# Other PSUM banks, and another order, for the last segment sums of a graph attention kernel

## The chip, the cores and the metric

The kernel runs on one core of a Trainium2 chip. The metric is device time in microseconds (us); shown is the median of three runs. A profiled execution has a time of its own, and its span is the time from the first to the last instruction.

## The reference, cut to what matters

There are 50,000 nodes with 96 features and 25,000 edges, sorted by `dst`; attention has 8 heads of 12 features.

```python
h = jnp.maximum(_layernorm(x), 0.0)
Q, K, V = h @ Wq + bq, h @ Wk + bk, h @ Wv + bv        # (N, 8, 12) each
E = edge_attr @ We + be
score = K[src] * Q[dst] / sqrt(12) * E
score = exp(clip(score.sum(-1, keepdims=True), -5.0, 5.0))
wV = segment_sum(V[src] * score, dst, num_segments=N)
Z = segment_sum(score, dst, num_segments=N)
out = x + (wV / (Z + 1e-06)).reshape(N, 96)
```

## The kernel before, in words

The edges are cut into 196 tiles of 128. Tile `t` is worked on with a partner from the other half of the list: pair `j` holds tiles `2j` and `2j+1`, the first from the lower half of the edges and the second from the upper half. There are `PR` = 98 pairs. Everything is float32 and written for raw engines with semaphores; each engine runs its own list of stages in a fixed order, staggered over the pairs.

For a pair, GpSimd (POOL) gathers the rows `x[src]` and `x[dst]` by indirect DMA. VectorE (DVE) takes their moments, ScalarE (ACT) normalises them into `hb` (line 330). TensorE (PE) turns the rows and the edge attributes into PSUM banks 0 and 1 (`transposes`, line 397), ACT copies them out (`turn`, line 339, semaphore `t_ok`), and PE projects them into two banks (`project`, line 406): banks 2 and 3 for even pairs, 4 and 5 for odd ones. ACT copies and scales the queries (line 345), DVE multiplies (541, 546), adds per head (551) and clips (558), ACT takes the exponential (`scores`, 350), and DVE forms the messages (562, `msg_ok`). A message tile has 104 columns, 96 of sums and 8 of weights.

The segment sum of a pair goes over two windows of 384 output rows, one for each tile of the pair. PE multiplies a tile's messages by a one-hot matrix of 128 edges by 384 rows, in three pieces of 128 rows: six products per pair, plus two with a `carry` matrix, which bring in the part of the previous tile that ends in this window's first row (`sums`, lines 410 to 434). The six pieces lie in banks 6 and 7, three quarters of a bank each; this is `acc`, and every pair uses it. Behind `acc_ok`, ACT copies the weights' sums (`z_up`, 368), DVE inverts them (`z_inverse`, 579), scales the sums in place (`means`, 583) and adds them to the rows of `x` that were fetched for the window (`finish`, 590, `rows_ok`). The sync engine (SP) then stores the two windows (line 259). Neighbouring windows of one side overlap in rows, so the store of a pair waits until that of the pair before has landed (`stored[k]`).

The last pair is special. Its two windows also take the shares of older tiles, so each of its six pieces is a sum of three products (lines 421 to 426): tiles `LAST[0]` for the first window and `LAST[1]` for the second, with the one-hot matrices `hotf`, which DVE makes early in the loop (`last_ok`). One piece is summed over its three tiles before the next begins.

PE's order of stages is `transposes(i+2)`, `project(i+1)`, `sums(i-1)` (lines 449 to 452). DVE's is, for step `i`: `times_q(i)`, `messages(i-1)`, `z_inverse(i-2)`, `times_e(i)`, `means(i-2)`, `finish(i-2)`, `head_sums(i)`, `clips(i)`, `onehots(i)`, moments of a later pair, with the small steps of the variance between them. ACT's is `z_up(i-2)`, `turn(i+2)`, `onehots1(i+1)`, `queries(i+1)`, `scores(i)`, `relu(i+3)`. Since `acc` has one place, `sums(j)` waits for `rows_ok` of pair `j-1` (line 418). After the last edges a branch (lines 454 on) is taken only for inputs that the windows can't hold.

Of the kernel before, what the change touches and what calls it, by code (L numbers as in the profile page):

```python
# [5 lines left out]
def gnn_edge_attention(nc, x, src, dst, edge_attr, wq, bq, wk, bk, we, be, wv, bv, out):  # L6
# [8 lines left out]
    ALU = mybir.AluOpType  # L15
# [30 lines left out]
    with ctx:  # L46
        def sb(name, shape, dt=f32):
            return ctx.enter_context(nc.sbuf_tensor(name, shape, dt))
# [63 lines left out]
        nodei = sb("nodei", [P, FN], i32)  # L112
        node = sb("node", [P, FN])
        left = sb("left", [P, TILES])
        zero = sb("zero", [P, C])
        fhot = [sb(f"fhot{b}", [P, FG, FN]) for b in range(2)]
        fx = sb("fx", [FN, D])
        fz = sb("fz", [FN, 2, H])
# [1 line left out]
        fo = sb("fo", [FN, D])  # L120


        ps = ctx.enter_context(nc.psum_tensor("ps", [P, 8, 512], f32))
        acc = ps[:, 6:8, :].rearrange("p b (q c) -> p (b q) c", c=P)[:, 0:2 * S, 0:C]

        def ps_p(b, lo, hi):
            return ps[:, 2 + 2 * b:4 + 2 * b, lo:hi]
# [65 lines left out]
        def need(eng, s, value):  # L193
            if value > 0:
                eng.wait_ge(s, value)
# [11 lines left out]
            return a[bass.ds(start, W), :].rearrange("(p s) d -> p (s d)", s=S)  # L207


        LAST = ((2 * PR - 4, 2 * PR - 2, 1), (2 * PR - 5, 2 * PR - 3, 2 * PR - 1))  # L210

        @block.sync
        def _(sp):
# [99 lines left out]
        @block.scalar  # L313
        def _(act):
            def spread(g):
                b = g % 2
                act.wait_ge(stat_ok, g + 1)
                nc.scalar.activation(lnv[:, b, :], dvar[:, b, :], ACT.Ln, bias=eps[:, :],
                                     scale=1.0 / D).then_inc(ln_ok, 1)
                act.wait_ge(ln_ok, g + 1)  # L320
                nc.scalar.activation(rst0[:, b, :], lnv[:, b, :], ACT.Exp, scale=-0.5).then_inc(rst0_ok, 1)

            def relu(j, half):
                b = j // 2 % 2
                if half == 0:
                    act.wait_ge(norm_ok, j // 2 + 1)
                    need(act, turned, j - 1)
                for k in range(2):
                    n = 4 * (j % 2) + 2 * half + k
                    last = nc.scalar.activation(hb[:, j % 2, 2 * half + k, :], (xs, xd)[half][:, j % RING, k, :],  # L330
                                                ACT.Relu, bias=nmr[:, b, n:n + 1], scale=rstd[:, b, n:n + 1])
                if half == 1:
                    last.then_inc(h_ok, 1)

            def turn(j):
                b = j % 2
                act.wait_ge(turned, j + 1)
                need(act, proj_ok, j - 1)
                nc.scalar.activation(tT[0:D, b, :, :], ps[0:D, 0:2, 0:3 * P], ACT.Copy).then_inc(t_ok, 1)  # L339

            def queries(j):
                b = j % 2
                act.wait_ge(proj_ok, j + 1)
                need(act, kq_ok, j - 1)
                nc.scalar.activation(qs[:, b, :, :], ps_p(b, 2 * D, 3 * D), ACT.Copy,
                                     scale=float(HD) ** -0.5).then_inc(q_ok, 1)

            def scores(j):
                act.wait_ge(clip_ok, j + 1)
                nc.scalar.activation(msgs[:, 2 * j:2 * j + 2, D:C], clip[:, j % 2, :, :], ACT.Exp).then_inc(exp_ok, 1)  # L350

            def onehots1(j):

                if j == 0:
                    act.wait_ge(drel_ok, 1)
                if j == PR - 1:
                    return
                nc.scalar.activation(gap1[:, j % 2, :], woff[:, :], ACT.Abs,  # L358
                                     bias=ndrel[:, 2 * j + 1:2 * j + 2]).then_inc(gap1_ok, 1)
                act.wait_ge(gap1_ok, j + 1)  # L360
                need(act, acc_ok, j - 2)
                nc.scalar.activation(hot1[:, j % 3, :], gap1[:, j % 2, :], ACT.Relu, bias=1.0,  # L362
                                     scale=-1.0).then_inc(onehot1_ok, 1)

            def z_up(j):
                act.wait_ge(acc_ok, j + 1)
                need(act, zinv_ok, j)
                nc.scalar.activation(zeps[:, :, :], acc[:, :, D:C], ACT.Copy, bias=1e-6).then_inc(zeps_ok, 1)  # L368

            for j, k in ((0, 0), (1, 0), (1, 1)):  # L370
                for side, a in enumerate((src, dst)):
                    lo = (k * PR + j) * P
                    act.dma_start(idx0[:, side, k, j:j + 1], a[lo:lo + P].unsqueeze(1)).then_inc(idx0_in[j], 16)
            nc.scalar.preload_act_table_set("natural_log_exp_and_others")
            act.wait_ge(blank, 2)
            for i in range(-4, PR + 2):
                at(z_up, i - 2)
                at(turn, i + 2)
                at(onehots1, i + 1)
                at(queries, i + 1)  # L380
                at(scores, i)
                at(lambda j: relu(j, 0), i + 3)
                at(lambda j: relu(j, 1), i + 3)
                group(spread, i + 4)

        @block.tensor
        def _(pe):
# [12 lines left out]
            def project(j):  # L400
# [6 lines left out]
                                                w_all[:, lo:hi], start=True, stop=True)  # L407
                last.then_inc(proj_ok, 1)

            def sums(j):  # L410
                b = j % 2
                pe.wait_ge(msg_ok, j + 1)
                if j < PR - 1:
                    pe.wait_ge(onehot_ok, j + 1)
                    pe.wait_ge(onehot1_ok, j + 1)
                else:
                    pe.wait_ge(last_ok, 1)
                need(pe, rows_ok, j)
                for k in range(2):
                    for s in range(S):  # L420
                        to = acc[:, S * k + s, :]
                        if j == PR - 1:
                            for n, t in enumerate(LAST[k]):
                                last = nc.tensor.matmul(to, hotf[:, 3 * k + n, s * P:(s + 1) * P], msgs[:, t, :],  # L424
                                                        start=n == 0, stop=n == 2)
                            continue
                        goes_on = s == 0 and j > 0
                        which = hot[:, b, :] if k == 0 else hot1[:, j % 3, :]
                        last = nc.tensor.matmul(to, which[:, s * P:(s + 1) * P], msgs[:, 2 * j + k, :],  # L429
                                                start=True, stop=not goes_on)  # L430
                        if goes_on:
                            last = nc.tensor.matmul(to, carry[:, b, k, :], msgs[:, 2 * j - 2 + k, :],  # L432
                                                    start=False, stop=True)
                last.then_inc(acc_ok, 1)
# [21 lines left out]
            with pe.If(unfit != 0):  # L456
                pe.sem_inc(hot_free, 2)
                fsum = ps[0:FN, 0, 0:C]
                with pe.Fori(0, FTILES) as n:
                    pe.wait_ge(facc_free, n + 1)  # L460
                    nc.tensor.matmul(fsum, ones[:, 0:FN], zero[:, :], start=True, stop=False)
                    with pe.Fori(0, TILES // (2 * FG)) as g:
                        for b in range(2):
                            pe.wait_ge(hot_ok, n * (TILES // FG) + g * 2 + b + 1)
                            for u in range(FG):
                                last = nc.tensor.matmul(fsum, fhot[b][:, u, :],
                                                        msgs[:, bass.ds(g * (2 * FG) + (b * FG + u), 1), :],
                                                        start=False, stop=False)
                            last.then_inc(hot_free, 1)
                    nc.tensor.matmul(fsum, ones[:, 0:FN], zero[:, :], start=False, stop=True).then_inc(facc_ok, 1)  # L470

        @block.vector
        def _(dve):
# [8 lines left out]
            def by_head(a):  # L482
                return a.rearrange("p k (h d) -> p k h d", d=HD)

            def wide(a):
                return a.unsqueeze(3).to_broadcast([P, a.shape[1], H, HD])
# [93 lines left out]

            def means(j):
                dve.wait_ge(zinv_ok, j + 1)
                V.tensor_tensor(by_head(acc[:, :, 0:D]), by_head(acc[:, :, 0:D]), wide(zinv[:, :, :]),  # L583
                                ALU.mult).then_inc(mean_ok, 1)

            def finish(j):
                dve.wait_ge(mean_ok, j + 1)
                dve.wait_ge(xw_in[j % XW], (j // XW + 1) * 32)
                slot = xw[:, j % XW, :, :].rearrange("p k (s d) -> p (k s) d", s=S)
                V.tensor_tensor(slot, acc[:, :, 0:D], slot, ALU.add).then_inc(rows_ok, 1)  # L590

            def work(i):
                at(times_q, i)
# [152 lines left out]
```

## Time and profile before

| what | value |
|---|---|
| median of three runs | 540.98 us (538.93 to 541.73) |
| the profiled execution's own time | 542.78 us |
| its span | 541.0 us |
| mean granted TensorE clock over the span | 0.973 |

```profile
PE 456.2 (84%) x3356; PEld 421.5 (78%) x3356; DVE 462.2 (85%) x1869; ACT 398.4 (74%) x1077; POOL 374.7 (69%) x403
PEclk9999999999999999999999979999999998999986
```

The first line gives each engine's busy time, its share of the span and its instructions; PEld is the loading of weights, which runs beside the products. The second line is the clock that TensorE was granted, in tenths of full speed, in 40 equal slices of the span. A float32 product leaves two records of each kind, so a count of 16 stands for eight products.

### The profile page before, as it was taken

The page shows a single profiled execution, that of the slowest core. Times are in us where ns is not written, and L with a number is a line of the kernel's source. Part 1 is how long each engine was busy: PE and PEld are TensorE (multiplying, and loading weights), DVE is VectorE, ACT ScalarE, POOL GpSimd, SP SyncE. Part 2 cuts the span into 40 slices and gives each one's busy share as a digit, 9 for nine tenths or more (in the row PEclk, how much of TensorE's full clock was granted, in tenths as well). Part 3 has the DMA queues.
Part 4 walks back from the last instruction along what each step waited for, and adds up shares of the span by engine and source line. Part 5 has one row for each costly group of instructions (what it writes and reads, how often), then busy time and mean ns, then how long its engine had stood idle before and what let it go on. Part 6 is the DMA issues. An engine that isn't in the chain of part 4 may idle for free.

```text
span 541.0 us, 12786 instructions
## 1 busy us (share of the span) xinstructions
PE 456.2 (84%) x3356; PEld 421.5 (78%) x3356; DVE 462.2 (85%) x1869; ACT 398.4 (74%) x1077; POOL 374.7 (69%) x403
## 2 busy tenths in 40 slices
PE   1279998988989988989989798999898898999954
PEld 0269888888878877878888698888887887888854
DVE  6556999999988988988999779999998997999761
ACT  0367888887877887877888768888888886888710
POOL 6777777777777777777777777777777777775000
PEclk9999999999999999999999979999999998999986
DMA  4733765758557576675575745756757566665311
GB/s 103 185 77 84 217 165 162 221 156 208 170 151 213 159 188 166 171 198 155 168 213 161 208 126 165 214 169 165 211 162 211 152 166 179 170 164 155 107 56 33
DMA packets 96586, 87.90 MB, mean 162 GB/s; under 512 B 39676, under 2 KB 90242, under 8 KB 96514
## 3 DMA queue, kind: packets, MB, share of 16 engines
q1 hardware_dynamic: 83106, 67.78, 43.2%
q0 software_dynamic: 12544, 19.29, 15.5%
q8 instruction: 28, 0.46, 0.4%
q14 instruction: 44, 0.36, 0.2%
q10 hardware_dynamic: 864, 0.00, 0.1%
HBM read 58.12 MB, written 28.90 MB: 161 GB/s over the span
## 4 chain that ended last, share of the span: by engine, by line
POOL 44%; issue 17%; DVE 17%; PE 12%; ACT 6%; DMA 3%; SPq 1%; POOLq 0%; ACTq 0%
POOL xs L308 22%; POOL xd L308 22%; PE ps L429 4%; DVE ps L583 3%; DVE xw L590 3%; ACT hb L330 3%; PE ps L406 3%; DMA xd<-in_x_dram,idx 2%; PE ps L397 2%; DVE zinv L579 2%; DVE stats L494 2%; PE ps L424 1%; PE ps L432 1%; DVE ssum L551 1%; DVE hot L570 1%
## 5 line engine op out<-in xcount | busy, mean ns | idle before, releaser
L308 POOL DMA_INDIRECT xd<-in_x_dram,idx x196 | 187.1, 955 | 59.7 <-issue 59.7
L308 POOL DMA_INDIRECT xs<-in_x_dram,idx x196 | 185.8, 948 | 60.6 <-issue 57.0
L429 PE MATMUL ps<-msgs,hot 128*128 128x104 f32 x1164 | 187.4, 285 | 33.7 <-DVE xw L590 28.8
L429 PEld LDWEIGHTS ps<-msgs,hot 128*128 128x128 f32 x1164 | 157.8, 197 | 46.4 <-issue 46.4
L406 PE MATMUL ps<-w_all,tT 97*128 97x96 f32 (+1 forms) x1176 | 173.4, 299 | 9.9 <-DVE msgs L562 9.7
L406 PEld LDWEIGHTS ps<-w_all,tT 97*128 97x128 f32 x1176 | 165.5, 197 | 14.3 <-issue 12.4
L339 ACT ACTIVATE tT<-ps 96x768 f32<-96x768 f32 x98 | 78.9, 805 | 47.4 <-PE ps L397 46.5
L397 PE MATMUL ps<-ident,hb 128*96 128x128 f32 x392 | 76.8, 292 | 16.7 <-ACT hb L330 11.2
L330 ACT ACTIVATE hb<-xs,nmr,rstd 128x96 f32<-128x96 f32 x196 | 79.5, 453 | 0.8 <-DVE nmr L535 0.8
L330 ACT ACTIVATE hb<-xd,nmr,rstd 128x96 f32<-128x96 f32 x196 | 79.5, 453 | 0.0
L590 DVE TENSOR_TENSOR xw<-ps,xw 128x576 f32<-128x576 f32 x98 | 74.2, 758 | 1.8
L432 PE MATMUL ps<-msgs,carry 128*128 128x104 f32 x384 | 75.8, 280 | 0.0
L583 DVE TENSOR_TENSOR ps<-ps,zinv 128x576 f32<-128x576 f32 x98 | 73.8, 753 | 0.1
L579 DVE RECIPROCAL zinv<-zeps 128x48 f32<-128x48 f32 x98 | 44.3, 452 | 31.0 <-ACT zeps L368 30.1
L397 PEld LDWEIGHTS ps<-ident,hb 128*96 128x96 f32 x392 | 42.2, 131 | 33.1 <-ACT hb L330 27.9
L432 PEld LDWEIGHTS ps<-msgs,carry 128*128 128x128 f32 x384 | 59.6, 196 | 0.0
L494 DVE BATCH_NORM_STATS2 stats<-xs 128x6 f32<-128x96 f32 x196 | 40.5, 249 | 22.0 <-DMA xd<-in_x_dram,idx 21.6
L358 ACT ACTIVATE gap<-woff,ndrel 128x384 f32<-128x384 f32 x97 | 58.5, 603 | 0.0
L397 PE MATMUL ps<-ident,ea 128*96 128x128 f32 x196 | 55.1, 281 | 0.0
L362 ACT ACTIVATE hot<-gap 128x384 f32<-128x384 f32 x97 | 50.7, 523 | 3.1
L570 DVE TENSOR_SCALAR hot<-woff,drel 128x384 f32<-128x384 f32 x97 | 42.3, 436 | 0.0
L494 DVE BATCH_NORM_STATS2 stats<-xd 128x6 f32<-128x96 f32 x196 | 39.4, 243 | 0.0
(89 smaller groups left out, 399.0 us busy)
## 6 DMA issues: line engine op xcount, KB each, us to landing
xw<-in_x_dram SPq DMA_DIRECT2D x196, 144.0 KB
out_dram<-xw SPq DMA_DIRECT2D x196, 144.0 KB
ea<-in_edge_attr_dram SPq DMA_DIRECT2D x27, 336.0 KB
xs<-in_x_dram,idx POOLq DMA_INDIRECT x196
xd<-in_x_dram,idx POOLq DMA_INDIRECT x196
ea<-in_edge_attr_dram SPq DMA_DIRECT2D x1, 288.0 KB
erow<-in_src_dram SPq DMA_DIRECT2D x1, 49.0 KB
erow<-in_dst_dram SPq DMA_DIRECT2D x1, 49.0 KB
```

What stands on the lines that cost most here:

```text
L308: nc.gpsimd.indirect_dma_start(into[:, j % RING, k, :], None, x[:, :], bass.IndirectOffsetOnAxis(ap=which, axis=0),).then_inc(gathered[j % ...
L330: last = nc.scalar.activation(hb[:, j % 2, 2 * half + k, :], (xs, xd)[half][:, j % RING, k, :], ACT.Relu, bias=nmr[:, b, n:n + 1], scale=r ...
L339: nc.scalar.activation(tT[0:D, b, :, :], ps[0:D, 0:2, 0:3 * P], ACT.Copy).then_inc(t_ok, 1)
L358: nc.scalar.activation(gap1[:, j % 2, :], woff[:, :], ACT.Abs, bias=ndrel[:, 2 * j + 1:2 * j + 2]).then_inc(gap1_ok, 1)
L397: last = nc.tensor.transpose(ps[0:D, k, part * P:(part + 1) * P], what, ident[:, :])
L406: last = nc.tensor.matmul(ps[:, 2 + 2 * b + k, lo:hi], tT[:, b, k, part * P:(part + 1) * P], w_all[:, lo:hi], start=True, stop=True)
L429: last = nc.tensor.matmul(to, which[:, s * P:(s + 1) * P], msgs[:, 2 * j + k, :], start=True, stop=not goes_on)
L432: last = nc.tensor.matmul(to, carry[:, b, k, :], msgs[:, 2 * j - 2 + k, :], start=False, stop=True)
L494: last = V.bn_stats(stats[:, b, 4 * (j % 2) + 2 * half + k, :], part[:, j % RING, k, :])
L579: V.reciprocal(zinv[:, :, :], zeps[:, :, :]).then_inc(zinv_ok, 1)
L583: V.tensor_tensor(by_head(acc[:, :, 0:D]), by_head(acc[:, :, 0:D]), wide(zinv[:, :, :]), ALU.mult).then_inc(mean_ok, 1)
L590: V.tensor_tensor(slot, acc[:, :, 0:D], slot, ALU.add).then_inc(rows_ok, 1)
```

## The change: where the last sums go, and in what order

`acc` becomes a function of the pair. Pair `PR-3` uses banks 0 and 1, those of the turned rows; pair `PR-1` uses banks 2 and 3, those of an even pair's projections (`PR` is even); every other pair stays in banks 6 and 7. The waits of `sums` follow. The last pair has a stage of its own: it fills both banks with zeros by a product of 512 columns each, and then adds the shares by age of their tile, those of the newest tiles last. One share that has no rows in two of its three pieces is left out there. `zero` grows from 104 to 512 columns.

```diff
-        zero = sb("zero", [P, C])
+        zero = sb("zero", [P, 4 * P])
-        acc = ps[:, 6:8, :].rearrange("p b (q c) -> p (b q) c", c=P)[:, 0:2 * S, 0:C]
+        def acc(j):
+            lo = {PR - 3: 0, PR - 1: 2 + 2 * (PR % 2)}.get(j, 6)
+            return ps[:, lo:lo + 2, :].rearrange("p b (q c) -> p (b q) c", c=P)[:, 0:2 * S, 0:C]
-        LAST = ((2 * PR - 4, 2 * PR - 2, 1), (2 * PR - 5, 2 * PR - 3, 2 * PR - 1))
+        LAST = ((2 * PR - 4, 1, 2 * PR - 2), (2 * PR - 5, 2 * PR - 3, 2 * PR - 1))
+            def last_sums():
+                pe.wait_ge(msg_ok, PR - 1)
+                pe.wait_ge(last_ok, 1)
+                lo = 2 + 2 * (PR % 2)
+                for b in range(2):
+                    nc.tensor.matmul(ps[:, lo + b, :], ones[:, :], zero[:, :], start=True, stop=False)
+                for n in range(3):
+                    if n == 2:
+                        pe.wait_ge(msg_ok, PR)
+                    for k in range(2):
+                        for s in range(S):
+                            if (k, n) == (0, 1) and s < S - 1:
+                                continue
+                            last = nc.tensor.matmul(acc(PR - 1)[:, S * k + s, :],
+                                                    hotf[:, 3 * k + n, s * P:(s + 1) * P], msgs[:, LAST[k][n], :],
+                                                    start=False, stop=n == 2 and S * k + s in (3, 2 * S - 1))
+                last.then_inc(acc_ok, 1)
             def sums(j):
                 b = j % 2
+                if j == PR - 1:
+                    last_sums()
+                    return
                 pe.wait_ge(msg_ok, j + 1)
-                if j < PR - 1:
-                    pe.wait_ge(onehot_ok, j + 1)
-                    pe.wait_ge(onehot1_ok, j + 1)
+                pe.wait_ge(onehot_ok, j + 1)
+                pe.wait_ge(onehot1_ok, j + 1)
+                if j == PR - 3:
+                    pe.wait_ge(t_ok, PR)
                 else:
-                    pe.wait_ge(last_ok, 1)
-                need(pe, rows_ok, j)
+                    need(pe, rows_ok, j if j < PR - 3 else j - 1)
```

The rest of the diff writes `acc(j)` for `acc` in `sums`, `z_up`, `means` and `finish`, takes the three-tile branch out of `sums`, and cuts `zero` to its first 104 columns in the branch that is not taken.

## Rows read from the trace of the kernel before

**Rows 1.** The page's chain that ended last: shares of the span by engine.
```profile
POOL 44%; issue 17%; DVE 17%; PE 12%; ACT 6%; DMA 3%; SPq 1%; POOLq 0%; ACTq 0%
```

**Rows 2.** The chain in order of time, from 515 us: start, length, work.
```profile
516.34 0.14 issue
...
518.52 0.22 ACT zeps L368
...
526.03 0.14 issue
526.16 7.24 PE ps L424 x36
...
533.42 0.22 ACT zeps L368
...
534.96 0.76 DVE xw L590
```

**Rows 3.** Stretches: length, busy time (instructions) per engine, granted clock, DMA share, GB/s.
```profile
509.40:515.40 6.00, 5.85 (x46) 5.62 (x46) 4.64 (x13) 2.57 (x7) 0.00 (x0) 1.00 0.16 52
515.40:521.00 5.60, 2.07 (x17) 1.86 (x16) 4.46 (x13) 0.76 (x3) 0.00 (x0) 1.00 0.15 53
...
522.00:523.00 1.00, 1.00 (x8) 1.00 (x7) 0.00 (x0) 0.00 (x0) 0.00 (x0) 0.60 0.62 206
...
526.10:532.60 6.50, 6.44 (x31) 6.47 (x32) 0.00 (x0) 0.00 (x0) 0.00 (x0) 0.51 0.13 45
```

**Rows 4.** Timeline of PE, the last projections and sums: start, length, work, idle before.
```profile
513.76 1.70 PE L406 MATMUL ps<-w_all,tT 97*128 97x192 f32 x12
...
516.48 0.44 PE L429 MATMUL ps<-msgs,hot 128*128 128x104 f32 x2 [1.02 <-DVE xw L590]
...
516.98 0.83 PE L429 MATMUL ps<-msgs,hot 128*128 128x104 f32 x6
517.65 0.39 PE L432 MATMUL ps<-msgs,carry 128*128 128x104 f32 x2
...
521.03 0.44 PE L429 MATMUL ps<-msgs,hot 128*128 128x104 f32 x2 [2.55 <-DVE xw L590]
```

**Rows 5.** Timeline of ACT and DVE, 510 to 522 us, columns as in rows 4.
```profile
510.34 0.81 ACT L339 ACTIVATE tT<-ps 96x768 f32<-96x768 f32 x1 [0.72 <-PE ps L397]
512.82 0.35 DVE L562 TENSOR_TENSOR msgs<-ps,msgs 128x192 f32<-128x192 f32 x1
517.38 0.35 DVE L562 TENSOR_TENSOR msgs<-ps,msgs 128x192 f32<-128x192 f32 x1
518.76 0.45 DVE L579 RECIPROCAL zinv<-zeps 128x48 f32<-128x48 f32 x1 [1.04 <-ACT zeps L368]
520.13 0.76 DVE L590 TENSOR_TENSOR xw<-ps,xw 128x576 f32<-128x576 f32 x1
521.39 0.22 ACT L350 ACTIVATE msgs<-clip 128x16 f32<-128x16 f32 x1 [2.66 <-DVE clip L558]
521.64 0.36 DVE L562 TENSOR_TENSOR msgs<-ps,msgs 128x192 f32<-128x192 f32 x1 [0.28 <-ACT msgs L350]
```

**Rows 6.** Timeline of weight loads one by one, in the last projection.
```profile
513.79 0.19 PEld L406 LDWEIGHTS ps<-w_all,tT 97*128 97x128 f32 x1
513.95 0.19 PEld L406 LDWEIGHTS ps<-w_all,tT 97*128 97x128 f32 x1
```

**Rows 7.** Timeline of the first 30 us, columns as in rows 4.
```profile
2.91 0.48 DVE L614 MEMSET carry<- 128x512 f32 x1 [0.15 <-issue]
5.96 0.43 DVE L621 CAST erowf<-erow 98x512 f32<-98x512 int32 x1 [1.41 <-DMA erow<-in_dst_dram]
8.41 1.02 PE L444 MATMUL ps<-dcol,top 128*128 128x196 f32 x2 [0.99 <-DVE dcol L632]
```

**Rows 8.** SP's waits, 500 to 542 us: total us, times, longest us.
```profile
SPq L195 <- DMA out_dram<-xw: 6.0, 4, 3.2
SPq L275 <- DMA out_dram<-xw: 3.7, 1, 3.7
```

More of the change, by code:

```diff
@@ L367, in z_up @@
                 need(act, zinv_ok, j)
-                nc.scalar.activation(zeps[:, :, :], acc[:, :, D:C], ACT.Copy, bias=1e-6).then_inc(zeps_ok, 1)
+                nc.scalar.activation(zeps[:, :, :], acc(j)[:, :, D:C], ACT.Copy, bias=1e-6).then_inc(zeps_ok, 1)
             for j, k in ((0, 0), (1, 0), (1, 1)):
@@ L408, in project @@
                 last.then_inc(proj_ok, 1)
+            def last_sums():
[15 more added lines that the diff above has]
+                last.then_inc(acc_ok, 1)
             def sums(j):
                 b = j % 2
+                if j == PR - 1:
+                    last_sums()
+                    return
                 pe.wait_ge(msg_ok, j + 1)
-                if j < PR - 1:
-                    pe.wait_ge(onehot_ok, j + 1)
-                    pe.wait_ge(onehot1_ok, j + 1)
-                else:
-                    pe.wait_ge(last_ok, 1)
-                need(pe, rows_ok, j)
+                pe.wait_ge(onehot_ok, j + 1)
+                pe.wait_ge(onehot1_ok, j + 1)
+                if j == PR - 3:
+                    pe.wait_ge(t_ok, PR)
+                else:
+                    need(pe, rows_ok, j if j < PR - 3 else j - 1)
                 for k in range(2):
                     for s in range(S):
[L421 to L426, printed above, removed]
+                        to = acc(j)[:, S * k + s, :]
                         goes_on = s == 0 and j > 0
@@ L460, in _ @@
                     pe.wait_ge(facc_free, n + 1)
-                    nc.tensor.matmul(fsum, ones[:, 0:FN], zero[:, :], start=True, stop=False)
+                    nc.tensor.matmul(fsum, ones[:, 0:FN], zero[:, 0:C], start=True, stop=False)
                     with pe.Fori(0, TILES // (2 * FG)) as g:
@@ L469, in _ @@
                             last.then_inc(hot_free, 1)
-                    nc.tensor.matmul(fsum, ones[:, 0:FN], zero[:, :], start=False, stop=True).then_inc(facc_ok, 1)
+                    nc.tensor.matmul(fsum, ones[:, 0:FN], zero[:, 0:C], start=False, stop=True).then_inc(facc_ok, 1)
         @block.vector
@@ L582, in means @@
                 dve.wait_ge(zinv_ok, j + 1)
-                V.tensor_tensor(by_head(acc[:, :, 0:D]), by_head(acc[:, :, 0:D]), wide(zinv[:, :, :]),
+                V.tensor_tensor(by_head(acc(j)[:, :, 0:D]), by_head(acc(j)[:, :, 0:D]), wide(zinv[:, :, :]),
                                 ALU.mult).then_inc(mean_ok, 1)
@@ L589, in finish @@
                 slot = xw[:, j % XW, :, :].rearrange("p k (s d) -> p (k s) d", s=S)
-                V.tensor_tensor(slot, acc[:, :, 0:D], slot, ALU.add).then_inc(rows_ok, 1)
+                V.tensor_tensor(slot, acc(j)[:, :, 0:D], slot, ALU.add).then_inc(rows_ok, 1)
             def work(i):
```

## The prediction, made before the change was run

> **What bounds the kernel now.** I read the page first, then the chain that ended last in order of time, then stretches of the end with their granted clock, then the timelines of the engines there. The page's chain lies on POOL for 44% of the span [rows 1]: that is the gathering in the loop, and the change touches no instruction of the loop before pair 95. (With `PR` = 98 the last three pairs are 95, 96, 97.) So only the end matters. There the chain is one circle passed round several times: PE's sums, ACT's `z_up`, DVE's inverse, `means` and `finish`, and then PE again, which was held by the one `acc`. For pair 97 it reads: sums from 526.16 (7.24 us), `z_up` at 533.42, `finish` at 534.96 for 0.76, ending at 535.72 [rows 2]; the stores and the end of the program fill the rest to 541.0. PE sat idle 1.02 us before the sums of pair 95 and 2.55 before those of 96, both times until `finish` (line 590) [rows 4], and the same wait stands before pair 97, whose sums begin 0.14 us after a `finish` [rows 2]. This idleness has a second price: the clock was 1.00 up to 521, fell within 522 to 523 (mean 0.60), and was 0.51 in the 6.5 us in which most of pair 97's sums ran [rows 3]. PE ran at its lower level, 1.2 GHz instead of 2.4.
>
> **The change part by part.**
>
> *Pair 95 into banks 0 and 1.* Its sums no longer wait for `finish` of pair 94 but for `t_ok` of pair 97, the copy that began at 510.34 and took 0.81 us, long past. Its messages were made at 512.82 [rows 5]. PE is busy with the last projections, 513.76 for 1.70 [rows 4], whose last weights leave the load path a little earlier, so the sums stream in behind at 515.4. A sum stage of eight products takes from its first product at 516.48 to `z_up` at 518.52, 2.04 us [rows 2, 4]; so `z_up` could go at 517.44. DVE however has its own order: `messages` of pair 96 comes first, at 517.38 for 0.35 [rows 5], and the inverse follows at 517.7 instead of 518.76. ACT needs 0.25 us for `z_up` with its handover, and that just fits. What follows on DVE moves by 1.06 us as one block: `finish` of pair 95 from 520.13 to 519.07, the exponential of pair 97 from 521.39 to 520.33, its messages from 521.64 to 520.58, ending at 520.94 [rows 5]. Gain here: 1.06 us, not the 1.1 that PE alone would give.
>
> *Pair 96 stays in banks 6 and 7*, but now waits for `finish` of pair 94, which ended when the chain's piece "issue" began, at 516.34 [rows 2]. What is late next is `msg_ok` of pair 96, at 517.73 [rows 5]. With the 0.14 us that a PE start takes after its release [rows 2] the sums begin at 517.87; behind that wait only these sums and the last ones are queued on PE, and nobody else needs them yet. Products of 104 columns follow at 0.112 us: six records from 516.98 to 517.65 [rows 4]. Sixteen take 1.78, so the next stage streams in at 519.65, and `acc_ok` comes near 519.9. ACT's order puts the exponential of pair 97 (to 520.55) ahead of `z_up` of pair 96, and DVE's puts the messages (to 520.94) ahead of the inverse. From there inverse to end of `finish` takes what it takes now at the end, 535.72 less 533.42 less 0.25 for `z_up`, 2.05 us [rows 2]: pair 96 is done at 523.0, hidden beside the last sums.
>
> *The last sums.* Now they are 18 products in 36 records; then they are 2 + 16, that is 4 records of 512 columns and 32 of 104. The cost of 512 columns in a row isn't in the trace. The nearest rows are the projections of 192 columns, whose weight loads go in step: 513.79 to 513.95, 0.16 us [rows 6], twice 192 columns at 2.4 GHz. By columns a record of 512 takes 0.43 us, the four 1.71. Bounds: no more than a record of 104 each, 0.45 in all, if the width were free; and in proportion to the one pair of 196 columns that stands alone at the beginning, 1.02 us for two [rows 7], 5.3 in all, which holds start and drain too. I take 1.71, nearest to the stream. The 32 others take 3.58. Start and drain that aren't hidden are 2.04 less 1.79, 0.25. In all 5.54 us from 519.65: `z_up` of pair 97 at 525.2. The wait for its messages (`msg_ok` of 97, at 520.94) stands ahead of the last twelve records, which come near 523.6, so it is hidden by 2.7 us. The wait for `last_ok` is long met. `z_up` thus comes 8.2 us earlier than 533.42. Of this 1.1 is the first block, some 3.7 the clock, and the rest the idle time of PE and the two passes round the circle, less 1.3 for the wider fills.
>
> The Trainium skill ("TensorE: Matmul & The Clock Gate", section on the back-to-back issue gap) gives two figures for 512 columns: N ÷ 2.4 GHz plus a small constant (216 ns) for a single gap, and 131 ns in a sustained stream. A float32 record being two passes in the rows, the second would make four records 1.05 us and the time 0.7 us shorter. The weight loads at 0.16 us for 192 columns agree with the first, and I stay with it.
>
> *Zeros of 512 columns.* A fill of 512 columns by DVE took 0.48 us, and DVE later sat idle 1.41 us until the edge rows arrived [rows 7]. The longer `zero` costs some 0.35 us in that idle time, so nothing; without this cover it would be 0.35.
>
> *SP.* No DMA is added. The stores of pairs 95, 96 and 97 can be issued near 519.8, 523.0 and 527.5, gaps of 3.2 and 4.5 us, where each waits for the landing of the one before. Landings held SP 6.0 us in four waits, the longest 3.2, and 3.7 us after the last store [rows 8]. Two issues and a usual landing fit into 3.2 us; a slow one does not (below).
>
> **Sum.** 542.78 of the profiled execution less 8.2 is 534.6, or 532.8 in span. That execution lies 1.8 us above the median of the runs, so for the median 540.98 − 8.2 = 532.8; with two new waits in a stream that I counted at nothing, 533.0.
>
> **The rivals.**
>
> *A: the clock falls anyway.* PE's two idle times are gone, and before 515.4 it was busy 5.85 of 6.00 us at 1.00 [rows 3]. But pair 96 still waits 0.4 us for its messages, and fills may not hold the clock as the rest does. If it falls where it fell now, at 522.2, the remaining 3.0 us of PE double: gain 5.2, time 535.8. If it falls at the start of the fills, 5.3 us double: gain 2.9, time 538.1. The Trainium skill (same page, "A second HAM failure mode: psum-queue depth-cycling") tells of a clock that swings when PE idles briefly between groups as it goes through banks; here such gaps are about 0.1 to 0.4 us, and no row has the clock falling after so little.
>
> *B: stores decide, or the timed runs had less to lose.* If every store took two issues and the longest wait, 0.8 + 3.7 = 4.5 us, then from 516.4 the last store could go at 529.9 instead of 527.5, and the gain is 5.8, time 535.2. If in the timed runs the clock had come back earlier in the last sums than in the profile, their 7.24 us were down to 4.3 and the gain is about 5.3, time 535.7.
>
> *C: no gain, for the clock is low from the beginning.* If PE fell to its lower level at 515.4, pair 95 took to 519.4, pair 96 to 523.5, and the last sums 10.6 us more: `z_up` at 534.3, and the time is 541.9, within noise.
>
> *D: slower.* The same low clock from 515.4, and fills that cost in proportion to the lone record, 5.3 us in place of 3.4: `z_up` at 536.2, 2.8 us later, time 543.8. The point from which it decides is a price of over 5 us for the four fills with the clock low throughout. The lone row [rows 7] is for it; the full clock at 515 and the stream of rows 6 are against.
>
> *E: it doesn't do what it says.* If DVE's order held the sums of pair 96 back to the end of `finish` of 95, as now, the circle would stay closed. Its wait is for `rows_ok` of 94 only, so I give this nothing of its own.
>
> **How the numbers follow.** The forecast has 0.65, A 0.13, B 0.15, C 0.04, D 0.03. A difference below about 0.5% (2.7 us) can't be told from none. The forecast, A and B lie beyond it, though A at its worst stands at its edge, so I put 0.92 on faster, 0.05 on within, 0.03 on slower. The range: the runs before spread from 538.93 to 541.73, so 2 us below the forecast take in that and the cheaper fills: 531.0. Above it reaches over B and the milder A: 536.8.
>
> **What would show it.** In the profile of the changed kernel PE's idle time before the sums of pair 95 is gone, that before 96 is at most 0.5 us, and the fills stand right behind with 0.43 us from one to the next. The clock is 1.00 until `z_up` of pair 97, 9.8 us behind the start of pair 95's sums; the sums of pair 97 take 5.5 us with the fills instead of 7.2 without. `z_up` to the end of the span stays 7.6 us. I am wrong if the clock falls before that, if SP waits for a landing before the last store, or if the stretch before pair 95 has moved by more than a microsecond, which would be the loop's own spread.

## The result, and the profile after

The changed kernel takes 533.87 us (median of 4 runs, 532.77 to 535.25); the kernel before took 541.36 us beside it (4 runs, 538.93 to 542.35). The ratio is 0.987, with a 95% interval of 0.9828 to 0.9911. The forecast was 533.0 with a gain of 8.0 us on its median of 540.98; measured are 7.5 us on these medians, 1.3% of the time. The profiled execution took 534.31 us with a span of 532.4.

The chain that ended last, in order of time, in the profile after (start, length, work):

```profile
517.29 0.26 DVE kq L565
517.55 0.27 DVE msgs L586
517.82 0.04 issue
517.87 0.47 PE ps L453 x2
...
519.45 0.45 PE ps L453 x4
519.90 1.74 PE ps L422 x4
521.64 3.56 PE ps L430 x32
525.20 0.02 issue
525.23 0.22 ACT zeps L374
525.45 0.02 issue
525.47 0.46 DVE zinv L603
525.93 0.02 issue
525.96 0.78 DVE ps L607
526.73 0.02 issue
526.76 0.76 DVE xw L614
```

In [rows 2] the sums of pair 97 stand behind a `finish`. Here none stands between the messages of pair 96 (line 586) and the last `z_up` (line 374): the circle is open, and PE's stream of sums, fills (line 422) and last sums (line 430) is the path. The timeline of PE, ACT and DVE in the same stretch (start, length, work, idle before it):

```profile
510.43 0.81 ACT L345 ACTIVATE tT<-ps 96x768 f32<-96x768 f32 x1 [0.72 <-PE ps L403]
515.39 0.39 PE L453 MATMUL ps<-msgs,hot 128*128 128x104 f32 x2
517.38 0.21 ACT L374 ACTIVATE zeps<-ps 128x48 f32<-128x48 f32 x1 [0.24 <-PE ps L453]
517.73 0.44 DVE L603 RECIPROCAL zinv<-zeps 128x48 f32<-128x48 f32 x1
517.87 0.47 PE L453 MATMUL ps<-msgs,hot 128*128 128x104 f32 x2 [0.52 <-DVE msgs L586]
519.65 0.30 PEld L422 LDWEIGHTS ps<-zero,ones 128*128 128x128 f32 x2
519.74 1.90 PE L422 MATMUL ps<-zero,ones 128*128 128x512 f32 x4
520.19 0.19 PEld L422 LDWEIGHTS ps<-zero,ones 128*128 128x128 f32 x1 [0.24 <-issue]
520.62 0.19 PEld L422 LDWEIGHTS ps<-zero,ones 128*128 128x128 f32 x1 [0.24 <-issue]
521.47 3.71 PE L430 MATMUL ps<-msgs,hotf 128*128 128x104 f32 x32
522.15 0.76 DVE L614 TENSOR_TENSOR xw<-ps,xw 128x576 f32<-128x576 f32 x1
```

Against [rows 4]: the sums of pair 95 begin at 515.39 with nothing ahead of them, where they had waited 1.02 us; those of pair 96 wait 0.52 us for messages, not 2.55 for `finish`; the fills follow without a gap, and the weight loads in them go 0.43 us apart (520.19 to 520.62). `finish` of pair 96 (line 614, at 522.15) runs beside the last sums. The clock, in stretches of the profile after (length, busy time and instructions of PE, PEld, DVE, ACT, POOL, granted clock, DMA share, GB/s):

```profile
515.40:519.70 4.30, 3.78 (x34) 3.61 (x33) 4.20 (x12) 0.76 (x3) 0.00 (x0) 1.00 0.20 69
519.70:521.50 1.80, 1.80 (x7) 0.84 (x7) 1.45 (x6) 0.31 (x2) 0.00 (x0) 1.00 0.39 134
521.50:525.20 3.70, 3.69 (x33) 3.52 (x31) 1.37 (x2) 0.00 (x0) 0.00 (x0) 1.00 0.27 94
```

Where [rows 3] had 0.51 in the last sums, it is 1.00 throughout.

A correction to the description of the kernel: the six pieces of `acc` lie 128 columns apart, so four are in the first of its two banks and two in the second. That matters for experiments 8 and 9 only.

### The profile page after: what moved, and what is told of

Read it like the earlier page. It is cut to its first block, busy times and chain, and to the rows that moved or that the text cites. A ratio compares the mean times of both kernels' runs of the same rounds, so it can differ in the third digit from the quotient of the medians.

```text
span 532.4 us, 12786 instructions
## 1 busy us (share of the span) xinstructions
PE 453.8 (85%) x3356; PEld 418.3 (79%) x3356; DVE 462.2 (87%) x1869; ACT 399.0 (75%) x1077; POOL 374.0 (70%) x403
## 4 chain that ended last, share of the span: by engine, by line
POOL 53%; issue 20%; DVE 9%; PE 8%; ACT 5%; DMA 3%; POOLq 0%; SPq 0%
POOL xs L314 27%; POOL xd L314 26%; ACT hb L336 3%; PE ps L453 3%; DMA xd<-in_x_dram,idx 3%; DVE ps L607 2%; DVE xw L614 2%; PE ps L403 1%; DVE zinv L603 1%; PE ps L412 1%; PE ps L456 1%; DVE stats L518 1%; PE ps L430 1%; ACT gap L364 1%; ACT lnv L324 0%
```

## The experiments

Executions of one kernel differ by 2 to 5 us, and in the profiles the last copy of turned rows starts anywhere from 509.10 to 511.84 us. So single effects are read from the profiles as **the closing stretch**: from the start of the last copy of turned rows (line 339 before, 345 after) to the start of `z_up` of pair 97. It is 533.42 − 510.34 = 23.08 us before and 525.23 − 510.43 = 14.80 after: 8.28 us less. Each kernel has one profile. Two kernels were profiled a second time (experiments 8 and 9), and there the same distances came out within 0.01 us. Medians are given beside the stretch.

**1. Pair 95 alone.** Pair 97 keeps banks 6 and 7, its old 18 products and its wait for `finish` of 96.

```diff
-            lo = {PR - 3: 0, PR - 1: 2 + 2 * (PR % 2)}.get(j, 6)
+            lo = {PR - 3: 0}.get(j, 6)
             def last_sums():
+                pe.wait_ge(msg_ok, PR)
+                pe.wait_ge(last_ok, 1)
+                pe.wait_ge(rows_ok, PR - 1)
...
```

> Only pair 95 goes to banks 0 and 1; pair 97 stays in 6 and 7 with its old products, order and wait. I measure the closing stretch, from the last copy of turned rows (line 339 of the kernel before) to z_up of pair 97: 23.08 us before, 14.80 after. Theory (the circle through acc and the clock, each part of it): pair 95 gains 1.1, pair 96 runs from 7.5 us after the copy, its finish ends 12.6 us after it, and pair 97 starts there behind 3.2 us of idle PE. With the clock at 1.00 the stretch is 17.1; with the clock fallen for most of the last sums it is 20 to 20.7. I expect the fall, as the idle time is longer than before: a gain of 2.5 to 3, time about 538.5. Rival (the gain sits in pair 97's own banks alone): under 1 us.

Measured: stretch 529.50 − 510.98 = 18.52 us, 4.56 less than before, where 20 to 20.7 was expected; median 538.36 against 542.02 (7 and 19 runs), ratio 0.9928 (0.9902 to 0.9954). Last sums and clock:

```profile
523.60 5.86 PE L425 MATMUL ps<-msgs,hotf 128*128 128x104 f32 x36 [3.15 <-DVE xw L609]
...
524.40:527.60 3.20, 3.20 (x17) 3.20 (x17) 0.00 (x0) 0.00 (x0) 0.00 (x0) 0.50 0.25 85
```

The gain, 4.56 us in the stretch and 3.7 in the median, rules out the rival that all sits in pair 97's banks. PE's one remaining wait is longer than any in the closing stretch before, 3.15 us, and the clock did fall behind it, but it was low only from 524.4 to 527.8, 3.4 us. I had expected it low for most of the last sums; it was low for somewhat more than half of them.

**2. Pair 97 alone**, with fills and new order; pair 95 stays in 6 and 7.

```diff
-            lo = {PR - 3: 0, PR - 1: 2 + 2 * (PR % 2)}.get(j, 6)
+            lo = {PR - 1: 2 + 2 * (PR % 2)}.get(j, 6)
-                if j == PR - 3:
-                    pe.wait_ge(t_ok, PR)
-                else:
-                    need(pe, rows_ok, j if j < PR - 3 else j - 1)
+                need(pe, rows_ok, j)
```

> Only pair 97 goes to banks 2 and 3, with fills and the new order; pair 95 stays in 6 and 7 and waits for finish of 94, pair 96 for finish of 95. Theory: the first two passes of the circle stay, with their idle times of 1.0 and 2.5 us, so the clock falls near 12 us after the copy as before; the last sums start without a pass of the circle but take up to 10.5 us at the lower level, and the closing stretch is 22 to 24 (23.08 before): no gain to speak of, time 540 to 542. Rival (banks and order of pair 97 bring the gain by themselves, the clock stays): stretch 18.0, a gain of 5, time 536.

Measured: stretch 528.75 − 509.10 = 19.65 us, a gain of 3.4; median 538.62 against 542.02, ratio 0.9947 (0.9927 to 0.9966). My theory had said no gain, and it fell short:

```profile
514.30:519.80 5.50, 2.02 (x17) 1.91 (x17) 4.36 (x12) 0.71 (x3) 0.00 (x0) 1.00 0.16 54
519.80:523.40 3.60, 3.60 (x17) 3.60 (x18) 0.63 (x3) 0.29 (x2) 0.00 (x0) 0.53 0.24 82
523.40:528.70 5.30, 5.30 (x36) 4.17 (x35) 1.98 (x3) 0.14 (x1) 0.00 (x0) 1.00 0.16 56
```

The clock fell as expected, even a little earlier than before. But from 519.8 PE had no more waits, and its clock was low only from 520.0 to 523.4, so the low level hit the sums of pair 96 (a stage of 3.5 us instead of 2.0) and not the last ones. In the kernel before it was low from 522.2 to 532.4: a second wait of 2.47 us fell into the low stretch, and the clock came back only within the last sums, 6.3 us after their start [rows 3]. By these two profiles the waits cost twice: behind one the clock falls, and with the next inside the low stretch it comes back later. No run changes the second wait alone.

**3. The kernel before, with PE kept busy.** Needless products stand in front of three stages.

```diff
             def sums(j):
+                for _ in range({PR - 3: 4, PR - 2: 10, PR - 1: 9}.get(j, 0)):
+                    nc.tensor.matmul(ps[:, 0, 0:C], ones[:, :], msgs[:, 0, :], start=True, stop=True)
```

> The kernel before, with 4, 10 and 9 needless products of 104 columns into bank 0 put in front of the sums of pairs 95, 96 and 97, sized to fit into the time in which PE waits there. Nothing else is changed, so the circle is whole. Theory (the clock fell because of PE's idle time and cost 3.6 us): the clock stays 1.00, pair 96's sums take 2.04 us and pair 97's 4.3, the closing stretch is 19.5, a gain of 3.6, time 537.5. Rival (the clock falls for another reason, or the products get in the way): stretch 23 or more, time 541 or more.

Measured: stretch 528.76 − 509.32 = 19.44 us; median 538.98 against 542.02, ratio 0.9945 (0.9919 to 0.997).

```profile
509.32 0.81 ACT L339 ACTIVATE tT<-ps 96x768 f32<-96x768 f32 x1 [0.71 <-PE ps L397]
...
524.49 4.24 PE L426 MATMUL ps<-msgs,hotf 128*128 128x104 f32 x36 [0.46 <-DVE xw L592]
528.76 0.21 ACT L368 ACTIVATE zeps<-ps 128x48 f32<-128x48 f32 x1 [6.50 <-PE ps L426]
...
514.00:521.00 7.00, 6.57 (x58) 6.29 (x57) 5.52 (x15) 0.97 (x4) 0.00 (x0) 1.00 0.16 55
521.00:524.40 3.40, 3.03 (x28) 2.86 (x26) 1.98 (x3) 0.21 (x1) 0.00 (x0) 1.00 0.20 65
524.40:528.80 4.40, 4.24 (x36) 4.09 (x36) 0.00 (x0) 0.04 (x1) 0.00 (x0) 1.00 0.20 67
```

The same 36 records that took 7.22 us take 4.24, and `z_up` of pair 95 comes 8.18 us after the copy in both kernels (518.52 − 510.34 and 517.50 − 509.32), so the needless products hold up nothing ahead of it. So 23.08 − 19.44 = 3.64 us of the gain are the clock alone; with every semaphore wait in place, work that computes nothing brings them.

**4. Pair 95 alone, with PE kept busy** ahead of the last sums, to take the clock out of experiment 1.

```diff
             def last_sums():
+                for _ in range(12):
+                    nc.tensor.matmul(ps[:, 2, 0:C], ones[:, :], msgs[:, 0, :], start=True, stop=True)
```

> The kernel with pair 95 alone moved, with 12 needless products of 104 columns into bank 2 ahead of the last sums, where PE sat idle for 3.15 us and the clock fell. Theory (its stretch of 18.52 us was 17.1 of circle and 1.4 of low clock): the clock stays at 1.00, the last sums take 4.25 us instead of 5.86 and the stretch is 16.9 to 17.1, time 537. Rival (the clock falls anyway, or the fall has nothing to do with idle PE): 18.5 or more.

Measured: stretch 528.36 − 511.47 = 16.89 us; median 535.40 against 543.19 (4 and 9 runs), ratio 0.9852 (0.9818 to 0.9886).

```profile
511.47 0.81 ACT L345 ACTIVATE tT<-ps 96x768 f32<-96x768 f32 x1 [0.72 <-PE ps L403]
...
524.09 4.24 PE L427 MATMUL ps<-msgs,hotf 128*128 128x104 f32 x36 [0.47 <-DVE xw L611]
528.36 0.21 ACT L374 ACTIVATE zeps<-ps 128x48 f32<-128x48 f32 x1 [6.66 <-PE ps L427]
...
524.00:528.30 4.30, 4.21 (x36) 4.09 (x36) 0.00 (x0) 0.00 (x0) 0.00 (x0) 1.00 0.23 72
```

From experiment 3 on, through this one to the changed kernel, the clock is 1.00 in the stretch, so the steps between them hold no effect of the clock. Taken in this order, the 8.28 us are the clock 3.64 (23.08 to 19.44), pair 95's banks 2.55 (to 16.89), and pair 97's banks with its order and fills 2.09 (to 14.80). In another order the shares would be others: alone, with the clock as it falls, pair 95's banks bring 4.56 and pair 97's with its fills 3.43. The last share stands in the profiles only. The median here lies 7.8 us below the kernel before, as much as the changed kernel's 7.5, though its stretch gains just 6.19; the intervals of the two ratios overlap, so whole runs don't tell these two kernels apart.

**5. The banks without the new order.** Both pairs moved, but pair 97 with its old 18 products, three in a row per piece, behind its messages; no fills.

```diff
-                for b in range(2):
-                    nc.tensor.matmul(ps[:, lo + b, :], ones[:, :], zero[:, :], start=True, stop=False)
-                for n in range(3):
...
+                pe.wait_ge(msg_ok, PR)
...
+                        tiles = [(n, t) for n, t in enumerate(LAST[k])]
+                        for m, (n, t) in enumerate(tiles):
...
+                                                    hotf[:, 3 * k + n, s * P:(s + 1) * P], msgs[:, t, :],
+                                                    start=m == 0, stop=m == len(tiles) - 1)
```

> Pairs 95 and 97 in the new banks, but pair 97 with its old products: three in a row per piece, 18 in all, no fills, all behind the messages of pair 97. Theory: the messages are there 10.5 us after the copy, the sums start 10.7 after it, 36 records take 4.03 and the drain 0.25, so the closing stretch is 15.0, only 0.2 over the changed kernel's 14.80: the order and its fills bring almost nothing, the banks bring the gain. Time 534. Rival (summing the older shares ahead is what brings the gain): the wait of 1.45 us and the full 18 products are paid, the stretch is 16.3 or more, or the clock falls in the wait and it is 18.

Measured: stretch 526.00 − 511.12 = 14.88 us; median 534.98 against 542.02 (4 and 19 runs), ratio 0.9874 (0.9836 to 0.9913).

```profile
511.12 0.81 ACT L345 ACTIVATE tT<-ps 96x768 f32<-96x768 f32 x1 [0.71 <-PE ps L403]
...
521.70 4.26 PE L424 MATMUL ps<-msgs,hotf 128*128 128x104 f32 x36 [1.11 <-DVE msgs L580]
526.00 0.21 ACT L374 ACTIVATE zeps<-ps 128x48 f32<-128x48 f32 x1 [4.65 <-PE ps L424]
```

The order with its fills is worth 0.08 us. With it PE's last stage starts 1.27 us earlier (9.31 us after the copy instead of 10.58), for the most part the wait of 1.11, and its sums take 0.54 less with four records fewer; the fills take 1.73 of that back (519.74 to 521.47). The wait did no harm to the clock here, which stayed 1.00 up to the end of the sums.

**6. The same without the two empty products.** In addition the two products whose tile has no rows in its piece are left out, as the changed kernel does.

```diff
-                        tiles = [(n, t) for n, t in enumerate(LAST[k])]
+                        tiles = [(n, t) for n, t in enumerate(LAST[k]) if (k, n) != (0, 2) or s == S - 1]
```

> New banks, old order, no fills, but without the two products whose tile has no rows in its piece: 32 records. Theory: starts 10.7 us after the copy, 3.58 plus 0.25: closing stretch 14.55, 0.2 less than the changed kernel with its new order. Rival (the new order wins): 15.2 or more.

Measured: stretch 523.83 − 509.40 = 14.43 us; median 534.05 against 541.96 (4 and 7 runs), ratio 0.9863 (0.9842 to 0.9884). The stretch is 0.37 us shorter than the changed kernel's: with the work equal, the old order is a little ahead of the new one with fills. In the medians of whole runs this can't be seen.

**7. Fills done twice.**

```diff
-                for b in range(2):
-                    nc.tensor.matmul(ps[:, lo + b, :], ones[:, :], zero[:, :], start=True, stop=False)
+                for m in range(2):
+                    for b in range(2):
+                        nc.tensor.matmul(ps[:, lo + b, :], ones[:, :], zero[:, :], start=True, stop=m == 0)
```

> The changed kernel with each fill done twice. Theory (a record of 512 columns is 0.43 us of a stream that nothing hides): closing stretch 14.80 plus 1.72, 16.5. Rival (fills run beside something): under 15.5.

Measured: stretch 526.79 − 510.28 = 16.51 us, 1.71 more than after, in one profiled run.

```profile
519.59 3.62 PE L423 MATMUL ps<-zero,ones 128*128 128x512 f32 x8
```

Eight records in 3.62 us, where four took 1.90: the fills lie on the path in full.

**8. No fills.** The first product in each bank opens it; all others there add.

```diff
-                for b in range(2):
-                    nc.tensor.matmul(ps[:, lo + b, :], ones[:, :], zero[:, :], start=True, stop=False)
-                                                    start=False, stop=...)
+                                                    start=n == 0 and S * k + s in (0, 4), stop=...)
```

> The changed kernel without the two fills: the first product in each of the two banks opens the bank, all others add. Theory (PE streams all the way and the fills are 1.7 us of it): 20 records of older tiles run while the messages of pair 97 are made, the closing stretch is 14.80 less 1.7, 13.1, and the time 532.2. Rival (the wait for the messages takes over where the fills go): the stretch is 14.0 or more, since the last twelve records can't start before 10.6 us after the copy.

Measured: stretch 523.31 − 510.23 = 13.08 us, 1.72 less than after; median 532.12 against 541.96 (4 and 7 runs), ratio 0.9824 (0.9801 to 0.9847).

```profile
519.54 3.74 PE L428 MATMUL ps<-msgs,hotf 128*128 128x104 f32 x32
...
523.31 0.21 ACT L374 ACTIVATE zeps<-ps 128x48 f32<-128x48 f32 x1 [2.85 <-PE ps L428]
```

The 32 records stream without a gap, so the rival's wait for the messages is hidden behind the 20 records of older tiles. Only without fills does the new order pay: 14.43 − 13.08 = 1.35 us against experiment 6. The Trainium skill ("PSUM — Partial Sum Buffer", section "The four PSUM rules") says that a product with the first flag clears the written marks over its whole bank, so that later groups there overwrite where they first write; by that one opening product serves the four pieces of the first bank here, and one the two of the second. No trace shows the marks themselves; what doing without fills brings is the 1.72 us above.

**9. No fills, and the last pair leaves in two parts**, cut at the bank: pieces 0 to 3, then 4 and 5, each with its `z_up`, inverse, `means` and `finish`; the first window's store goes out behind the first part.

```diff
+            def way_out(k):
+                j = PR - 1
+                q = slice(0, 4) if k == 0 else slice(4, 6)
+                dve.wait_ge(zeps_ok, j + 1 + k)
+                V.reciprocal(zinv[:, q, :], zeps[:, q, :]).then_inc(zinv_ok, 1)
...
-                if k == 0:
-                    sp.wait_ge(rows_ok, j + 1)
+                if k == 0 or j == PR - 1:
+                    sp.wait_ge(rows_ok, j + 1 + k)
```

> No fills, and the last pair leaves in two parts, by bank: pieces 0 to 3, then 4 and 5, each with its own z_up, inverse, means and finish, and the first window stored behind the first part. Theory: z_up of the first part 12.7 us after the copy, the second part's sums end 0.45 later; DVE then has six operations in place of three, and the last window's store is issued some 0.5 us earlier than in the kernel without fills: copy to the end of the span 19.9 us. Rival (DVE's three more fixed costs eat it): no shorter than the kernel without fills, 20.4.

Measured: copy to the end of the span 529.5 − 511.59 = 17.9 us (19.9 expected, 20.1 without halves); median 531.46 against 541.96 (4 and 7 runs), ratio 0.9816 (0.9791 to 0.9841). To tell this from experiment 8, both ran again side by side.

> The changed kernel without fills once more, in more rounds and beside its version with two halves, to measure the two against each other. 8.3 us below the kernel before by the stretches and the first runs' 9.8: I expect a ratio of 0.982 to 0.984 and a stretch of 13.1 again.

> No fills and two halves once more. In the first profile the last finish ended no earlier (15.36 us after the copy against 15.37), but the span ended 2.2 us earlier, of which the last landing was 1.7 (1.4 us of wait against 3.1). Theory (the first window's store is out 0.5 us earlier and shares the queue less): the median is 0.5 to 0.7 us below the one without halves, and the last landing varies from run to run. Rival (halves shorten the last landing by 1.7 us each time): 2 us below.

(The "8.3 us below the kernel before by the stretches" in the first of these is a slip: 23.08 − 13.08 is 10.0.) Measured, no fills again: stretch 523.01 − 509.93 = 13.08 us as before, median 533.66 (5 runs), ratio 0.983 (0.9798 to 0.9862) against 543.19 (9 runs). With halves: median 531.57 (5 runs), ratio 0.9785 (0.9753 to 0.9818). SP's waits from 515 us to the end (total us, times, longest), first without halves, then with:

```profile
SPq L281 <- DMA out_dram<-xw: 3.3, 1, 3.3
```

```profile
SPq L281 <- DMA out_dram<-xw: 1.4, 1, 1.4
```

The last `finish` ends no earlier with halves, 15.36 us after the copy (527.20 − 511.84) against 15.37 (525.30 − 509.93): the first `z_up` comes 0.45 us earlier (12.63 us after the copy instead of 13.08), but DVE's six operations take 2.50 us (524.70 to 527.20) where three took 2.05 (523.25 to 525.30). What is shorter is the last landing, in both profiles, 1.4 us against 3.1 and 3.3. So my "0.5 to 0.7 us" was too small in this second batch (2.1 us between the medians) and right in the first (0.66). Why the last landing is shorter isn't settled. The first window's store is issued 0.95 us before the second (526.27 and 527.22) instead of 0.43, but other kernels here, with the usual pair of issues, had last landings anywhere from 2.2 to 3.7 us. No experiment separated the two.

## Why the prediction was right, point by point

The forecast's times stand on the clock of the profile before. In the profile after, the copy that opens the closing stretch starts 0.09 us later, so all times below compare to within 0.1 us.

- *The circle and its end.* Pair 95's sums were put at 515.4 (515.39), the inverse at 517.7 (517.73), pair 96's sums at 517.87 (517.87) and the end of its `finish` at 523.0 (522.15 + 0.76 = 522.91). DVE's messages, not PE's banks, were named as what is late next, and the row says so: idle 0.52 us, released by line 586. That idle time was put at up to 0.5.
- *The last sums.* `z_up` was put at 525.2 and came at 525.23; the stage was put at 5.54 us, and from 519.74 it took 5.5.
- *The price of 512 columns.* The choice between 0.45, 1.71 and 5.3 us for four records, made by a row of 192 columns, held: 1.72 (experiment 8) and 1.71 (experiment 7). Of the two figures of the Trainium skill ("TensorE: Matmul & The Clock Gate", section "Back-to-back issue gap") the single gap of 216 ns, taken twice per float32 record, comes to the 0.43 us seen (520.19 to 520.62); by the 131 ns of a sustained stream the records would be 0.26 apart.
- *The clock.* "Some 3.7" was given as its share; experiment 3 shows 3.64. Rival A, that it falls anyway, did not come: it was 1.00 past an idle time of 0.52 us here, and past 1.11 us in experiment 5. That is no proof that such gaps are harmless: in the loop of the kernel before it fell behind two idle times of 0.87 and 0.55 us (last section), which the prediction didn't weigh.
- *Stores.* Issues were put near 519.8, 523.0 and 527.5 and came at 519.87, 522.93 and 527.54, each at the end of its `finish`; rival B's store chain did not decide.
- *What was off.* "From `z_up` to the end stays 7.6 us" missed: it was 532.4 − 525.23 = 7.2 (before, 541.0 − 533.42 = 7.6), as the last landing took 3.3 us of SP's time and not 3.7 as in [rows 8]. The profiled span therefore shrank by 8.6 us and not 8.2. The medians moved by 7.5, within their spread of some 3 us on either side; which of landing, loop and clock makes the 0.7 us between 7.5 and 8.2 can't be told from these runs. The 0.2 us that the sum added for two new waits stands in no row and showed in none.
- *What the forecast did not see.* It costed the order and the fills in one sum with the bank and so credited the change as a whole. It named the 1.3 us for fills but not that old order in new banks would do as well. The sum holds both and they all but cancel, so the time came right without showing it: in the runs the order with fills brings 0.08 us (experiment 5), and less than nothing at equal work (experiment 6).

## What to carry to other kernels

When several stages pass one accumulator round a circle of engines, look for buffers whose last reader is already done at the end of the program: moving two of the last three stages there opened the circle and brought 8.20 of the 8.28 us, and the reordering beside it next to nothing until its own overhead was gone. Read the granted clock beside PE's waits: a stage behind two waits can run at half speed, and then removing a wait is worth more than its length. Price a width that the trace doesn't hold by the spacing of weight loads in a stream, not by the duration of a lone record.

## What the runs showed of the hardware

- Waits of 2.5 and 3.15 us of PE were followed by a fall to the lower clock; those of 0.5 and 1.1 us in the closing stretch were not. With PE busy without a wait throughout, the clock was low for 3.4 us in experiments 2 and 1 (520.0 to 523.4, 524.4 to 527.8); in the kernel before, with a wait of 2.47 us inside the low stretch, for 10.2 us (522.2 to 532.4). I had expected low clock up to the end in both experiments.
- The length of one wait doesn't settle it. In the loop of the kernel before, PE sat idle 0.87 us before 239.71 and 0.55 us before 242.01, and the clock fell at 242.3 and was back at 245.7. At 310.6 it fell within a wait of 2.18 us that ended at 310.89, so that only 0.3 us of idle time lay inside the low stretch, and it came back at 317.4. No run here tells more of what makes it fall or rise. The rows (columns as above):

```profile
242.00:244.00 2.00, 1.99 (x11) 2.00 (x11) 1.97 (x12) 1.47 (x5) 1.44 (x2) 0.58 0.52 155
...
310.00:312.00 2.00, 1.11 (x4) 1.14 (x5) 1.89 (x8) 1.72 (x5) 1.39 (x3) 0.64 0.56 164
...
316.00:318.00 2.00, 2.00 (x14) 2.00 (x14) 0.16 (x1) 0.27 (x2) 1.49 (x2) 0.65 0.64 162
```

- Needless products lifted the clock and made a kernel faster by 3.0 us in its median (experiment 3); in experiment 4 they took 1.63 us off the stretch of experiment 1 (18.52 to 16.89).
- The landing of the last pair of stores held SP between 2.2 and 3.7 us in kernels that issue it in the same way; issued 0.95 us apart it was 1.4 twice.
